# Second segments whose projections, key parts and gather are moved ahead, in an eight-core attention kernel

## The chip, the cores and the metric

The kernel runs as one program on the 8 cores of one Trainium2 chip, each core on two of the sixteen images. The metric is the device time of the slowest core in microseconds (us). Engines are named as in the profile: PE (TensorE), ACT (ScalarE), DVE (VectorE), POOL (GpSimd) and SP (SyncE, which issues DMAs). The cores exchange no data.

## The reference, cut to what matters

An image of 128 channels x 1024 positions goes through a convolutional attention, then as 1024 tokens of 128 channels through four layers of block-sparse attention (two of them followed by a small feed-forward net, FFN), then through a mixture of eight experts. The middle part takes most of the time:

```python
kc = kb.mean(3); vc = vb.mean(3)                 # blocks of C = 4 tokens, 256 blocks, 8 heads of 32
sc = einsum('bhsd,bhnd->bhsn', q, kc) * scale    # every query against every earlier block
pc = msoftmax(sc, cmask)
oc = einsum('bhsn,bhnd->bhsd', pc, vc)
top_idx = top_k(where(not_own, pc, -1.0), 1)[1]  # the best block that isn't the query's own
sk, sv = gathered keys and values of own and best block
of = softmax attention over those 8 tokens
ow = softmax attention over the token and the one before it
o = g0 * oc + g1 * of + g2 * ow                  # gates from x @ Wg
x = x + o @ Wo
```

## The kernel before, in words

**Segments and steps.** A layer of an image is cut into two *segments* of 512 tokens, so a core has 4 layers x 2 images x 2 = 16 segments, numbered 0 to 15. An even one is a *first* segment (`g == 0`, its queries see 128 blocks), an odd one a *second* segment (`g == 1`, 256 blocks, so two *chunks* `c`). A segment holds R = 4 *tiles* of 128 tokens, and a tile two *units* of four heads. PER = 8 units make a segment, UNITS = 128 in all. All engines run the same loop over *steps* `s` = 0 to 127 (`q = s % 8`), each with its own order of work written out by hand, and meet by semaphores. Each engine takes its instructions in the order of the code.

**One unit through the engines.** PE makes the scores of unit s+1 (line 1326); DVE takes their negated maximum (`largest`, line 1777, tile `neg_max` or `neg_last`); ACT exponentiates head by head into `e_tok` (line 1136); PE transposes (line 1397); ACT evacuates as `e_blk`; DVE marks the best block (`candidates`, line 1786); PE sorts out ties with a triangular matrix (lines 1423, 1424); ACT evacuates as `hot`; PE gathers keys and values of the best block by multiplying `hot` with them (`gather`, lines 1360 and 1365); ACT evacuates the values as `v_sel` (line 1197); DVE multiplies keys with queries and sums them (`prod`, line 1794, and `lg`, line 1800). In DVE's order one step is: candidates of s, maximum of s+1, slow work of the step (terms, means, sums), `prod` and `lg` of s-1, reciprocals.

**The weights of a tile.** For each tile DVE gives `smax`, POOL subtracts it (`selection_less`, `ls`, line 1587), ACT exponentiates, DVE sums (line 1826), POOL multiplies with the gates (`gate`, line 1625), DVE takes reciprocals (line 1836), POOL makes the weights and products (`weights`, `terms_of`), DVE adds them (`add_terms`, `o_tok`, line 1849). The reciprocals of tile 3 of a segment fall in step 1 of the next segment, those of tile 0 in step 3, and DVE stands in front of its own reciprocals until POOL has gated.

**The gather in parts.** `gather` has two forms. *Whole*: a float32 matmul for each head against `kv` as it is (line 1360). *Split*: the own chunk's keys and values stand as a high and a low part in `kv_part`, and each head takes two matmuls in the faster float32r form (line 1365). The high part is a copy by ACT (`high`, line 1129), the low part a subtraction by DVE (`low_part`, line 1026); each is made in two halves. Before, first segments gather whole in q = 0 to 3, second ones in q = 0 and 1. `high` is called in q = 1 and 2 at the place between the evacuation of `e_blk` and the exponentials; `low_part` in q = 4, 5 of first and q = 2, 3 of second segments.

**Jobs and places.** The projections that prepare segment k are *jobs* on PE with an evacuation on ACT: `ht` (transposed normalised rows), `qt` (queries), `kc`, `vc` (block means), `qk`, `vg` (queries and keys, values and gates of a tile). Those that finish it are `ot`, `wo` and, with an FFN, `fht`, `ff1`, `ff2`. `HEAD` and `TAIL` give each its step (relative to the segment's first step, or from the next segment's) and one of four *places* in a step: 0 ahead of the transposes, 1 behind the transposes and scores, 2 behind `pv`, 3 behind `hot`. In ACT's order place 1 lies ahead of the exponentials, place 2 between them and `v_sel`, and place 3 behind `hot`. The jobs and the transposes, `pv` and `hot` use four PSUM banks in turn.

**Rows.** `ht` needs the normalised rows `hn_head`, which POOL makes by four instructions (`head_norm`, line 1533), called behind the last tile of the segment two ahead. Behind `terms_of(tile)` POOL's order is `selection_less(tile + 1)`, then the norms, then the next tile's `own_products` (line 1517), `gate` and so on. `own_products` of the next segment's first rows come ahead of the gate of tile 3.

**Warming.** Ahead of `ot`, where PE waits for `o_tok`, `keep_warm` issues 6 or 10 matmuls whose result nobody reads (line 1309; `WARM`), 6 for the tail of a first segment and 10 for that of a second.

FFN tails fall in segments 5 to 8 and 13 to 15 and behind the last one.

## Time and profile before

| what | value |
|---|---|
| median of 3 runs | 1137.21 us (1135.55 to 1144.97) |
| span of the profiled execution, slowest core | 1134.2 us |
| spans of the eight cores | 1125.8 to 1134.2 us |
| busy PE, DVE, ACT, POOL | 1052.4, 872.6, 756.6, 681.0 us |
| steps in this execution | from about 96 to 1021 us |

The page gives the span from the first to the last instruction of the profiled execution and no other time of it; the median of the runs is 3.0 us above that span. A step is read between the starts of two `neg_max` (or `neg_last`) instructions of DVE.

### The profile page before, as it was taken

How to read it: one execution, taken by the hardware profiler on the slowest of the kernel's cores; microseconds unless marked ns; L12 is line 12 of the kernel's file. 1: busy time of each engine (PE TensorE's matmuls, PEld its weight loads, DVE VectorE, ACT ScalarE, POOL GpSimd, SP SyncE). 2: the span in 40 equal slices, each digit the busy share in tenths (PEclk: the TensorE clock that was granted, in tenths of full speed). 3: DMA queues.
4: the chain of work that ended last, by engine and by line, in shares of the span. 5: the costliest groups of instructions: out<-in, count | busy, mean ns of one | idle time of the engine just before them, and what ended most of it. 6: DMA issues, size and time to landing. Idle time of an engine off the chain costs nothing.

```text
span 1134.2 us, 22780 instructions; the slowest of 8 cores (1125.8 to 1134.2 us)
## 1 busy us (share of the span) xinstructions
PE 1052.4 (93%) x7524; PEld 729.8 (64%) x7524; DVE 872.6 (77%) x1801; ACT 756.6 (67%) x2365; POOL 681.0 (60%) x1072
## 2 busy tenths in 40 slices
PE   4988999999999999889998999999999998998898
PEld 2755566766676677567766676667666765665676
DVE  4363778797878887878877887888788876788786
ACT  2345687868786868667776777787768775864343
POOL 2112557586758684958676767685768677576310
PEclk9989999999999999999998999999999998998999
DMA  4000000000000000000000000000000000001000
GB/s 128 1 19 28 1 10 2 11 1 11 1 10 1 30 1 11 1 11 1 7 5 6 25 2 11 5 7 2 10 6 6 2 10 1 30 1 56 1 19 20
DMA packets 8034, 14.53 MB, mean 13 GB/s; under 512 B 1208, under 2 KB 3968, under 8 KB 7792
## 3 DMA queue, kind: packets, MB, share of 16 engines
q1 hardware_dynamic: 7920, 13.08, 3.6%
q8 instruction: 63, 1.03, 0.4%
q14 instruction: 51, 0.42, 0.1%
HBM read 6.80 MB, written 2.10 MB: 8 GB/s over the span
## 4 chain that ended last, share of the span: by engine, by line
PE 39%; DVE 30%; ACT 15%; POOL 9%; issue 7%; DMA 1%; SPq 0%; DVEq 0%; POOLq 0%; ACTq 0%
ACT e_tok L1136 7%; PE ps L1365 6%; DVE neg_max L1777 5%; PE ps L1326 4%; PE ps L1397 4%; DVE hot L1786 3%; DVE prod L1794 3%; DVE lg L1800 3%; DVE o_tok L1849 2%; POOL own_prod L1517 2%; DVE kv_part L1026 2%; ACT v_sel L1197 2%; PE ps L1412 2%; PE ps L1490 2%; DVE lg L1856 2%
## 5 line engine op out<-in xcount | busy, mean ns | idle before, releaser
L1136 ACT ACTIVATE e_tok<-ps,neg_max 128x128 f32<-128x128 f32 (+1 forms) x384 | 156.5, 423 | 102.8 <-DVE neg_max L1777 102.8
L1365 PE MATMUL ps<-kv_part,hot 128*128 128x256 f32 x1152 | 188.4, 306 | 0.0
L1365 PEld LDWEIGHTS ps<-kv_part,hot 128*128 128x128 f32 x1152 | 155.2, 190 | 18.2 <-issue 10.4
L1326 PE MATMUL ps<-k_mean,big_a 32*128 32x256 f32 (+1 forms) x1024 | 153.8, 376 | 4.0 <-ACT e_tok L1136 3.4
L1794 DVE TENSOR_TENSOR prod<-ps,qs 128x512 f32<-128x512 f32 x128 | 87.7, 685 | 81.9 <-ACT v_sel L1197 81.4
L999 POOL TENSOR_TENSOR terms<-v_sel,pt 128x512 f32<-128x512 f32 x126 | 146.9, 1226 | 4.9
L1849 DVE TENSOR_REDUCE o_tok<-terms 128x256 f32<-128x1792 f32 (+1 forms) x64 | 141.2, 2207 | 1.1 <-POOL terms L1553 1.1
L1786 DVE TENSOR_SCALAR hot<-e_blk,e_top 128x512 bf16<-128x512 f32 x192 | 100.9, 534 | 36.9 <-ACT e_blk L1073 34.4
L1073 ACT ACTIVATE e_blk<-ps 128x512 f32<-128x512 f32 x192 | 116.5, 633 | 18.2 <-PE ps L1397 17.1
L1397 PE MATMUL ps<-const,e_tok 128*128 128x128 f32 x768 | 123.9, 284 | 0.9 <-ACT hot L1073 0.3
L1326 PEld LDWEIGHTS ps<-k_mean,big_a 32*128 32x128 f32 x1024 | 77.2, 184 | 53.4 <-issue 41.0
L1073 ACT ACTIVATE hot<-ps 128x512 fp32r<-128x512 f32 x192 | 111.2, 626 | 0.0
L1517 POOL TENSOR_TENSOR own_prod<-qs,kv 128x256 f32<-128x256 f32 (+1 forms) x64 | 105.7, 1662 | 5.8 <-ACT kv L1073 5.8
L1397 PEld LDWEIGHTS ps<-const,e_tok 128*128 128x128 f32 x768 | 84.1, 141 | 37.3 <-ACT hot L1073 13.9
L1360 PE MATMUL ps<-kv,hot 128*128 128x256 f32 x384 | 102.9, 391 | 0.0
L1197 ACT ACTIVATE v_sel<-ps 128x512 f32<-128x512 f32 x128 | 79.3, 620 | 21.5 <-PE ps L1365 13.2
L1777 DVE TENSOR_REDUCE neg_max<-ps 128x4 f32<-128x512 f32 (+1 forms) x96 | 90.9, 947 | 0.8 <-PE ps L1333 0.7
L1800 DVE TENSOR_REDUCE lg<-prod 128x16 f32<-128x512 f32 x128 | 87.8, 686 | 4.4
L1562 POOL TENSOR_TENSOR terms<-kv,pt 128x256 f32<-128x256 f32 (+1 forms) x64 | 89.6, 1401 | 0.1
L1625 POOL TENSOR_TENSOR sums<-sums,gates 128x24 f32<-128x24 f32 x64 | 15.0, 235 | 112.7 <-DVE sums L1826 111.7
L1136 ACT ACTIVATE e_tok<-ps,neg_last 128x256 f32<-128x256 f32 (+1 forms) x128 | 52.1, 421 | 41.8 <-DVE neg_last L1777 41.8
L1136 ACT ACTIVATION_READ_ACCUMULATOR e_tok<-ps,neg_max 128x1 f32 x384 | 79.6, 207 | 0.0
(241 smaller groups left out, 2306.2 us busy)
## 6 DMA issues: line engine op xcount, KB each, us to landing
kv_prev<-kv SPq DMA_DIRECT2D x16, 254.0 KB
w<-nsa_w SPq DMA_DIRECT2D x1, 1050.0 KB
w<-nsa_w SPq DMA_DIRECT2D x2, 525.0 KB, 3.7
kv<-x SPq DMA_DIRECT2D x2, 512.0 KB, 7.0
x_store<-v_sel SPq DMA_DIRECT2D x2, 512.0 KB, 2.6
qs<-x_store SPq DMA_DIRECT2D x2, 512.0 KB, 3.2
own_prod<-moe_w SPq DMA_DIRECT2D x2, 512.0 KB, 4.8
out<-kv SPq DMA_DIRECT2D x4, 256.0 KB, 2.0
```

What stands on the lines that cost most here:

```text
L999: return engine.tensor_tensor(terms[:, u // CH % 2, a * P:(a + 1) * P, 0:R].rearrange("p (h d) j -> p h j d", h=HC), v_sel[:, u % VSLOTS, ...
L1073: ins = nc.scalar.activation(dst, src, func, **kw)
L1136: nc.scalar.activation(e_tok[:, s % 2, h, 0:n], score(s, h), ACT.Exp, bias=max_of(s)[:, h:h + 1], accum_out=sums[:, t, 0, a * HC + h:a * H ...
L1326: last = nc.tensor.matmul(score(u, h), qT[rows, a, t * P:(t + 1) * P], k_mean[rows, seg // G % 2, a, 0:n], start=pair == 0, stop=False)
L1365: last = nc.tensor.matmul(dst, one, kv_part[:, c, part, a * HC + h, :], start=(c == 0 and part == 0), stop=(c == g and part == PARTS - 1))
L1397: last = nc.tensor.transpose(dst[:, h * P:(h + 1) * P], e_tok[:, s % 2, h, c * P:(c + 1) * P], ident)
L1517: nc.gpsimd.tensor_tensor(own_prod[:, slot:slot + n].rearrange("p j (h d) -> p j h d", h=H), q, keys, ALU.mult).then_inc(own_mul, 1)
L1777: nc.vector.tensor_reduce(max_of(u).rearrange("p (k b) -> p k b", k=PAIRS), scores(u), AX.X, ALU.max, negate=True).then_inc(negmax_ready, 1)
L1786: nc.vector.tensor_scalar(hot0[:, c, :], chunks(e_blk, u)[:, c, :], e_top[:, 0:1], None, ALU.is_ge).then_inc(hot0_ready, 1)
L1794: nc.vector.tensor_tensor(prod[:, u % 2], gathers[:, :, :, 0, :], q.unsqueeze(2).broadcast_to([P, HC, R, DH]), ALU.mult).then_inc(kdot_rea ...
L1800: nc.vector.tensor_reduce(lg[:, t, a * HC:(a + 1) * HC, R:2 * R], prod[:, u % 2], AX.X, ALU.add).then_inc(sel_ready, 1)
L1849: nc.vector.tensor_reduce(o_tok[:, r, :], terms[:, tile % 2, :, 0:terms_count(tile)], AX.X, ALU.add).then_inc(o_ready, 1)
```

## The change

1. `HEAD` becomes two lists. First segments keep theirs. For second segments every job moves: `ht` from 4 steps ahead (place 3) to 5 steps ahead (place 1), and the last, `vg 2`, from step 0 of the segment to place 3 of the step before it, so that the projections lie in steps 3 to 7 of the first segment before.
2. `head_norm` for second segments is called behind tile 2 and no longer behind tile 3.
3. Second segments gather split in every unit (`WHOLE_UNITS[1]` = 0). `high` for them is called at the end (place 3) of the step before the segment and of its step 0; `low_part` in q = 0 and 1.
4. The warming matmuls are gone.
5. `ot` moves from place 0 to place 1 of step 4.

```diff
-        TAIL = ((4, 0), (4, 2), (6, 1), (6, 3), (7, 1), (7, 3))
-        HEAD = (((-4, 3), "ht"), ((-3, 1), "qt 0"), ((-3, 2), "qt 1"), ((-2, 2), "kc"), ((-2, 2), "qk 0"),
-                ((-2, 3), "qk 3"), ((-1, 1), "vg 3"), ((-1, 2), "vc"), ((-1, 2), "qk 1"), ((-1, 3), "vg 0"), ((0, 1), "qk 2"),
-                ((0, 2), "vg 1"), ((0, 3), "vg 2"))
+        TAIL = ((4, 1), (4, 2), (6, 1), (6, 3), (7, 1), (7, 3))
+        FIRST_HEAD = (((-4, 3), "ht"), ((-3, 1), "qt 0"), ((-3, 2), "qt 1"), ((-2, 2), "kc"), ((-2, 2), "qk 0"),
+                      ((-2, 3), "qk 3"), ((-1, 1), "vg 3"), ((-1, 2), "vc"), ((-1, 2), "qk 1"), ((-1, 3), "vg 0"), ((0, 1), "qk 2"),
+                      ((0, 2), "vg 1"), ((0, 3), "vg 2"))
+        SECOND_HEAD = (((-5, 1), "ht"), ((-5, 3), "qt 0"), ((-3, 1), "qt 1"), ((-3, 2), "qk 0"), ((-3, 3), "qk 3"), ((-2, 1), "vg 3"),
+                        ((-2, 2), "kc"), ((-2, 2), "qk 1"), ((-2, 3), "vg 0"), ((-1, 1), "qk 2"), ((-1, 2), "vc"), ((-1, 2), "vg 1"),
+                        ((-1, 3), "vg 2"))
+        HEADS = (FIRST_HEAD, SECOND_HEAD)
...
-            for (n, place), job in HEAD:
+            for (n, place), job in HEADS[k % G]:
...
-        WARM = (6, 10)
-
-        WHOLE_UNITS = (2 * CH, CH)
+
+        WHOLE_UNITS = (2 * CH, 0)
+        LOW_STEP = (2 * CH, 0)
...
-                        if now and q in (1, 2):
+                        if now and g == 0 and q in (1, 2):
                             high(seg, q - 1)
...
                         evacuate_all(s, 3)
+                        if now and q in (0, PER - 1) and (s + 1) // PER % G == 1:
+                            high((s + 1) // PER, (q + 1) % PER)
...
-                            if n == 0:
-                                keep_warm(bank, WARM[g])
...
-                        if r == R - 1:
-                            if seg and has_ffn(seg - 1) and seg - 1 + GROUPS < SEGS:
-                                norm("head", seg - 1 + GROUPS)
-                            if seg + G < SEGS:
-                                head_norm(seg + G)
+                        if r == R - 1 and seg and has_ffn(seg - 1) and seg - 1 + GROUPS < SEGS:
+                            norm("head", seg - 1 + GROUPS)
+                        if r == R - 1 - seg % G and seg + G < SEGS:
+                            head_norm(seg + G)
...
-                            if WHOLE_UNITS[seg % G] <= q < WHOLE_UNITS[seg % G] + CH:
-                                low_part(dve, nc.vector, seg, q - WHOLE_UNITS[seg % G], low_ready)
+                            if LOW_STEP[seg % G] <= q < LOW_STEP[seg % G] + CH:
+                                low_part(dve, nc.vector, seg, q - LOW_STEP[seg % G], low_ready)
```

## Rows read from the trace of the kernel before

**Rows 1.** The page: its span, and the chain that ended last by engine.

```profile
span 1134.2 us, 22780 instructions; the slowest of 8 cores (1125.8 to 1134.2 us)
...
PE 39%; DVE 30%; ACT 15%; POOL 9%; issue 7%; DMA 1%; SPq 0%; DVEq 0%; POOLq 0%; ACTq 0%
```

**Rows 2.** Windows (busy by engine, PE clock), segments 10 and 11.

```profile
679.00:730.20 51.20, 47.97 (x358) 32.99 (x354) 42.20 (x80) 37.27 (x133) 37.33 (x62) 1.00 0.02 7
730.20:790.70 60.50, 59.49 (x480) 41.67 (x484) 50.18 (x85) 47.56 (x148) 39.46 (x62) 1.00 0.02 6
```

**Rows 3.** Windows of single steps, from one maximum to the next.

```profile
692.20:697.28 5.08, 4.60 (x34) 2.95 (x34) 4.97 (x8) 4.54 (x16) 3.51 (x7) 1.00 0.00 0
...
703.87:710.64 6.77, 6.12 (x45) 3.58 (x46) 5.16 (x9) 4.87 (x17) 6.27 (x11) 1.00 0.01 4
...
744.85:751.60 6.75, 6.75 (x58) 4.75 (x53) 6.10 (x10) 5.94 (x18) 4.23 (x10) 1.00 0.01 4
...
758.89:767.03 8.14, 8.09 (x64) 5.37 (x67) 7.51 (x12) 6.15 (x19) 7.56 (x13) 1.00 0.01 2
```

**Rows 4.** Timeline of POOL behind tile 2 of segment 9.

```profile
691.70 0.30 POOL L1587 TENSOR_TENSOR ls<-lg,smax 128x64 f32<-128x64 f32 x1 [1.47 <-ACT e_blk L1073]
691.95 2.15 POOL L1517 TENSOR_TENSOR own_prod<-qs,kv 128x256 f32<-128x256 f32 x2
...
695.36 0.23 POOL L1625 TENSOR_TENSOR sums<-sums,gates 128x24 f32<-128x24 f32 x1
```

**Rows 5.** Timeline: reciprocals with their waits, the row makers, FFN segment 6 last.

```profile
696.58 0.29 DVE L1836 RECIPROCAL inverse<-sums 128x24 f32<-128x24 f32 x1
...
704.98 3.13 POOL L1533 TENSOR_SCALAR hn_head<-xa,mv,rstd 128x128 f32<-128x128 f32 x4
...
710.12 0.30 DVE L1836 RECIPROCAL inverse<-sums 128x24 f32<-128x24 f32 x1 [1.58 <-POOL sums L1625]
...
467.83 0.30 DVE L1836 RECIPROCAL inverse<-sums 128x24 f32<-128x24 f32 x1 [3.02 <-POOL sums L1625]
```

**Rows 6.** Timeline of ACT and DVE in the first steps of segment 11.

```profile
736.02 1.18 ACT L1073 ACTIVATE e_blk<-ps 128x512 f32<-128x512 f32 x2
...
736.83 1.00 DVE L1786 TENSOR_SCALAR hot<-e_blk,e_top 128x512 bf16<-128x512 f32 x2
...
744.12 1.17 ACT L1129 ACTIVATE kv_part<-kv 128x1024 fp32r<-128x1024 f32 x1
...
746.10 0.47 ACT L1136 ACTIVATE e_tok<-ps,neg_max 128x256 f32<-128x256 f32 x1 [0.81 <-DVE neg_max L1777]
```

**Rows 7.** DVE in step 1 of segment 11, and all low parts.

```profile
745.98 2.27 DVE L1849 TENSOR_REDUCE o_tok<-terms 128x256 f32<-128x2048 f32 x1
...
748.86 0.69 DVE L1794 TENSOR_TENSOR prod<-ps,qs 128x512 f32<-128x512 f32 x1 [0.27 <-ACT v_sel L1197]
...
L1026 DVE TENSOR_TENSOR kv_part<-kv,kv_part x32: 1204/1218/1610, 128.6 to 998.8; 128x1024 fp32r<-128x1024 f32 x32
```

**Rows 8.** PE around `ot` in step 4 of segment 11, and its next transposes.

```profile
761.30 1.46 PE L1309 MATMUL ps<-maskb,identb 128*128 128x512 bf16 x6
...
762.61 1.09 PE L1281 MATMUL ps<-const,o_tok 128*128 128x128 f32 x8
...
772.24 0.60 PE L1397 MATMUL ps<-const,e_tok 128*128 128x128 f32 x4
```

**Rows 9.** Groups by line (busy us, mean ns): gathers, split and whole.

```profile
L1365 PE MATMUL ps<-kv_part,hot 128*128 128x256 f32 x1152 | 188.4, 306 | 0.0
...
L1360 PE MATMUL ps<-kv,hot 128*128 128x256 f32 x384 | 102.9, 391 | 0.0
```

**Rows 10.** POOL's products beside a low part, and in segment 10.

```profile
752.77 3.19 POOL L999 TENSOR_TENSOR terms<-v_sel,pt 128x512 f32<-128x512 f32 x2
...
699.08 2.15 POOL L999 TENSOR_TENSOR terms<-v_sel,pt 128x512 f32<-128x512 f32 x2
```

**Rows 11.** Windows of PE alone (busy, granted clock), segment 6.

```profile
480.00:488.00 8.00, 5.72 (x31) 0.79 0.00 1
```

## The prediction

> **What bounds the kernel now.** I read the page's chain first: PE holds 39% of it, DVE 30, ACT 15 and POOL 9 [rows 1]. No engine is the bound throughout, so a gain or a loss counts only in the step where that engine is late. I therefore took the starts of DVE's maxima as the clock of the steps. A plain first segment takes 51.2 us, a plain second one 60.5, 111.7 a pair [rows 2]; almost all of the kernel's time repeats this pattern eight times, with FFN work added in some.
>
> The shortest step of a first segment takes 5.08 us, the one behind step 1 of a second segment 6.75 [rows 3]. In those the cycle is: maximum, exponentials on ACT, v_sel, products and sums on DVE, candidates, next maximum. It crosses ACT and DVE, so whatever is put between the maximum and v_sel on ACT, or between v_sel's products and the next maximum on either, is paid in full, and DVE's slow work is free only as far as it ends before v_sel. Longer steps have a second cause. In the step of 6.77 us the reader is to see DVE standing 1.58 us before its reciprocals [rows 3, 5]: POOL has made rows for 3.13 us and then the own products before it gates. In the step of 8.14 PE is busy for 8.09 and stays full until step 1 of the next first segment [rows 3]; the full second segment has PE at 59.49 of 60.50, the first at 47.97 of 51.20 [rows 2]. So PE bounds the last half of a second segment, and DVE, ACT and POOL by turns the rest.
>
> **The change part by part.** All terms are changes to the profiled span of 1134.2 us, and are put on the median, 3.0 above it.
>
> *Rows behind tile 2.* POOL makes the rows of seven second segments (3, 5, ... 15) in 3.13 us each [rows 5]. Behind tile 2 the call stands behind selection_less and ahead of the next iteration. There POOL has no gap: ls ends at 692.0, own products start at 691.95 (starts overlap ends a little), and the gate of tile 3 comes at 695.36 with no wait named [rows 4]. Queued behind the rows are thus two or three own products, the block total and the gate; DVE waits for the gate in its reciprocals. The gate moves to 698.49; with its own 0.23 and the hop DVE goes on at about 698.8. Without it DVE started them at 696.58, itself unhindered [rows 5]. The step grows by 2.2 us, in the shortest step of all, where everything is on the cycle. 7 x 2.2 = +15.4. Below, I bound it by 0 (if own products had slack I don't see) and 3.13 each.
>
> *Rows gone from behind tile 3.* The stall of 1.58 in step 3 goes, in five plain first segments; I count 1.5. In segments 6 and 8 it was 3.02 [rows 5], as a norm also stands there; the norm stays, so 2.7. That is -7.5 and -5.4, -12.9 together. What is late next in that step is DVE itself, whose 5.16 busy us [rows 3] are near the 5.08 of the shortest step. So moving the rows gives +2.5 by itself: the stall doesn't go, it moves two steps ahead and grows.
>
> *The copy of the high part.* It costs ACT 1.17 at most [rows 6], about 1.0 where pipelined. Before, in q = 1 and 2, it lay ahead of the exponentials, where ACT waited for DVE's maximum anyway: the wait of 0.81 behind it is what is left of its cover [rows 6]. Now it stands behind hot and ahead of the next e_blk. In the step before a second segment's second maximum e_blk ends at 737.20, and the two candidates, from 736.83, take 1.00 in place of twice a half at once, the second starting just behind that end [rows 6]: no slack. Queued behind the copy are pvt and both e_blk, and DVE waits for these. I take 0.9 of 1.0, 8 x 0.9 = +7.2. The second half, in step 0, takes the place of the evacuations of vg 1 and vg 2 that leave this step; between 0 and 1.0 I take 0.2, 8 x 0.2 = +1.6.
>
> *The low part.* In step 0 it falls in a wait of DVE. In step 1 it stands behind the sum of terms: 745.98 + 2.27 + 1.22 + 0.2 for the small sum = 749.67, where prod began at 748.86 after a wait of 0.27 [rows 7]. So +0.8, 8 x 0.8 = +6.4. It leaves q = 2 and 3. In q = 2 DVE was late before v_sel by some 0.35 (bounds 0 and 1.2, its length): 8 x -0.35 = -2.8. In q = 3 PE is the bound and its going is free. Beside a low part POOL's two products took 3.19 us instead of 2.15 [rows 10]; this burden moves with it to a place where POOL waits.
>
> *Split gather.* A whole matmul is two records of 102.9/384 = 0.268 us, two split ones take 2 x 188.4/1152 = 0.327; four heads save 0.84 a unit, two units a second segment [rows 9]. That is 13.4 us of PE in all. It falls in steps 1 and 2 of second segments, where ACT and DVE make the cycle. Taken at nothing; what hides the gain is the 6.75 us cycle; bound -13.4.
>
> *Jobs of second heads.* Three (qk 2, vg 1, vg 2) leave step 0 of the second segment, the others move 1 to 2 steps earlier in the first one, where PE has 3 us of room [rows 2]. None adds to place 2 of a step. Taken at nothing, besides the above. SP's loads for second segments start a step sooner and hide as before.
>
> *Warming and ot.* In step 4 of second segments six warming matmuls take 1.46 and ot follows at 762.61 [rows 8]. With ot behind the transposes, these can start as soon as the exponentials end, ahead of o_tok. But wo then waits for ot's evacuation, which stands behind both e_blk, and only behind wo comes the gather; carrying that through, the next transposes (772.24 [rows 8]) come 0.7 earlier, with bounds 0 and 1.46. 8 x -0.7 = -5.6. In first segments the same order makes wo, and the gather behind it, late, where PE was waiting with its warming: between 0 and ot's 1.09 [rows 8] I take +0.4, 7 x 0.4 = +2.8.
>
> *Clock.* Without the warming PE stands longer in first segments. In this trace a poorly filled stretch of segment 6 is followed by a granted clock of 0.79 over 8 us [rows 11], which is 3.4 us at 1.2 instead of 2.4 GHz: 1.7 us of PE work lost. Most of this hides in steps where PE has room; between 0 and 8 x 1.7 = 13.6 I take +2.
>
> Sum: 15.4 - 12.9 + 7.2 + 1.6 + 6.4 - 2.8 - 5.6 + 2.8 + 2 = +14.1 us, 1148.3 of span, **1151.3 us** for the median.
>
> **The rivals.**
>
> *The moved work hides and the kernel gets faster.* One mechanism: PE's queue, not ACT and DVE, times the whole pair, so that the losses of steps 0 to 2 fall into waits. It has its place in the first four steps of each segment and decides from the point at which e_blk and the gate have over 1 us of slack. Then the gains alone stand: -12.9 - 2.8 - 5.6 = -21.3, 1116 us. For it speaks PE at 93% in second segments and more; against it the missing waits in rows 4 and 6.
>
> *Given back.* The stall behind tile 2 holds, but ACT and the low part cost half of what I say and split gathers win half a microsecond in a second segment's two steps: 14.1 - 7.6 - 4 = +2.5, 1140 us; up to 1% slower belongs here. For it: PE is shown busy for all 6.75 us of the step behind step 1 [rows 3].
>
> *The clock becomes the bound.* With a gap of over 2 us behind the candidates of step 2 (PE has done its gather and waits for exponentials that wait for the late reciprocals), and another in step 4 where ten warming matmuls stood, each first segment drops to 1.2 GHz, at 1.7 to 3.4 us of lost work. If steps 3 to 5 then run by PE: 14.1 - 2 + 7 x 2.5 = +29.6, 1167 us. Speaking for it: rows 11. Against it: PE has room there. The Trainium skill, TensorE: Matmul & The Clock Gate, Part 1 on the HAM clock gate, says that the chip gates the array's clock by how busy it has lately been, with half rate for idle. By that rule every first segment would drop and this rival's time would hold; the trace agrees for segment 6, and doesn't show a plain segment without warming.
>
> *The change does nothing of note* (a new order that PE's own full queue hides in both directions) is part of the second.
>
> **How the numbers follow.** About 1% of the time, 11.4 us, is what a measurement here can tell from no change. Forecast (1144 to 1160) 0.55; given back (1129 to 1148, with no net effect) 0.23; faster, 1116, 0.12; clock, 1160 to 1172, 0.10. The forecast's lower quarter lies within 1%, so: faster by over 1% 0.12, within 0.27, slower 0.61. The range 1129 to 1169 leaves out the faster case and the end of the clock case. The unknown costs at their ends (the stall at 3.13 each gives +6.6, at 0 -15.4) stay inside.
>
> **What would show it.** Right: the step behind step 1 of first segments at about 7.3 us, with DVE waiting 2 us for the gate right behind hn_head and own products; the step behind step 3 at about 5.3 with no such wait; the steps behind 7, 0 and 1 at second segments' heads longer by 0.9, 0.2 and 0.8, e_blk behind kv_part's copy; step 4 of second segments shorter. Wrong: POOL idle ahead of tile 3's gate, or e_blk waiting for PE and not for the copy. Granted clock below 1.00 in plain first segments would move the time to the clock rival. The prediction fails most easily by the sign of small terms counted eight times: 0.9 us less in a pair's sum is 7 us.

## The result, and the profile after

The changed kernel takes 1190.1 us (median of 4 runs, 1186.8 to 1202.1) against 1136.4 before on the same chip: ratio 1.046, 95% interval 1.039 to 1.053. The forecast was 1151.3 with a range of 1129 to 1169, so the loss is some 53 us and not 14. (In the run of 1202.1 the four cores of one die show a granted clock of 0.89 to 0.90; such slow runs are in the medians and left out of the ratios, here and below.)

First the page of the kernel after: span, granted clock in 40 slices, and the chain by engine.

```profile
span 1185.0 us, 22540 instructions; the slowest of 8 cores (1178.5 to 1185.0 us)
...
PEclk9988889898989899979998898989898989899899
...
PE 46%; DVE 18%; ACT 14%; POOL 9%; issue 7%; DMA 5%; SPq 0%; ACTq 0%; DVEq 0%; POOLq 0%
```

PE's share of the chain has grown from 39 to 46% [rows 1], and its clock row shows 8s and a 7 all along. That invites one reading, "the clock is the loss", and half of the experiments below are there to test it.

I call *stretch n* of a segment the time from the n-th of its maxima to the next; the four steps of [rows 3] are stretches 2 and 4 of segment 10 and stretches 2 and 4 of segment 11. The windows below begin and end 0.12 us ahead of the maxima's starts, which leaves the lengths as they are. The windows of segments 10 and 11, whole, and then by stretch (columns: window and its length, busy us and count of each engine, granted clock, DMA share, GB/s):

```profile
704.76:759.41 54.65, 50.53 (x355) 35.65 (x354) 42.84 (x80) 39.20 (x139) 37.22 (x62) 0.94 0.03 8
759.41:824.45 65.04, 59.52 (x463) 41.54 (x466) 52.74 (x85) 46.44 (x141) 39.12 (x62) 0.92 0.01 4
...
718.01:725.04 7.03, 6.55 (x45) 4.42 (x41) 4.90 (x8) 5.11 (x16) 6.46 (x11) 1.00 0.00 0
...
731.62:738.46 6.84, 6.84 (x32) 4.74 (x32) 5.34 (x9) 4.49 (x16) 4.18 (x11) 0.74 0.00 1
738.46:746.43 7.97, 7.50 (x59) 5.30 (x58) 6.92 (x18) 4.34 (x14) 4.99 (x6) 1.00 0.01 2
759.41:769.64 10.23, 8.36 (x69) 5.67 (x68) 7.68 (x10) 7.29 (x24) 4.08 (x9) 1.00 0.04 15
769.64:778.22 8.58, 5.73 (x27) 2.92 (x31) 6.41 (x9) 5.70 (x16) 5.64 (x6) 0.68 0.01 3
778.22:786.52 8.30, 8.30 (x60) 6.13 (x56) 7.14 (x10) 5.18 (x16) 2.67 (x9) 0.71 0.00 1
...
792.83:799.67 6.84, 6.49 (x59) 4.65 (x56) 6.41 (x10) 5.08 (x17) 6.42 (x11) 1.00 0.01 2
799.67:808.91 9.24, 8.98 (x81) 7.16 (x79) 6.41 (x17) 6.52 (x17) 5.57 (x10) 1.00 0.01 2
```

The stretches of the kernel before that these need beside [rows 3]: stretch 5 of segment 10, and 0, 1 and 5 of segment 11.

```profile
710.52:717.12 6.60, 6.60 (x45) 5.15 (x45) 6.46 (x18) 3.93 (x13) 5.88 (x10) 1.00 0.00 0
730.08:737.63 7.55, 6.95 (x50) 4.85 (x49) 5.96 (x10) 6.22 (x23) 1.37 (x5) 1.00 0.06 17
737.63:744.72 7.09, 6.73 (x63) 4.21 (x65) 3.87 (x8) 6.39 (x22) 5.37 (x8) 1.00 0.05 21
...
766.91:775.07 8.16, 8.16 (x74) 6.56 (x70) 6.40 (x17) 5.42 (x15) 5.32 (x9) 1.00 0.00 0
```

The plain first segment grew by 3.4 us (51.2 to 54.65): stretch 2 by 1.95, stretch 5 by 1.4. The plain second one grew by 4.5 (60.5 to 65.04): stretch 0 by 2.7, stretches 1 and 2 by 1.5 each, stretch 5 by 1.1, with 1.3 given back in stretch 4 and 1.0 in stretch 3 (6.31 for 7.29).

Stretch 2 of the first segment is 7.03 us, near the forecast's 7.3. POOL, then DVE, of the kernel after:

```profile
717.91 3.31 POOL L1537 TENSOR_SCALAR hn_head<-xa,mv,rstd 128x128 f32<-128x128 f32 x4
721.19 1.97 POOL L1521 TENSOR_TENSOR own_prod<-qs,kv 128x256 f32<-128x256 f32 x2
...
724.36 0.24 POOL L1629 TENSOR_TENSOR sums<-sums,gates 128x24 f32<-128x24 f32 x1
...
724.63 0.30 DVE L1839 RECIPROCAL inverse<-sums 128x24 f32<-128x24 f32 x1 [2.04 <-POOL sums L1629]
```

The reader is to see the rows ahead of the own products and the gate, and DVE standing 2.04 us for the gate, where it stood for nothing before [rows 4, 5]. Stretches 0 and 1 of the second segment are not as forecast. In the kernel before, POOL's products came behind the two candidates, which end at 737.83 [rows 6]:

```profile
738.38 2.15 POOL L999 TENSOR_TENSOR terms<-v_sel,pt 128x512 f32<-128x512 f32 x2
```

ACT, DVE, POOL and PE of the kernel after there:

```profile
765.20 1.06 ACT L1133 ACTIVATE kv_part<-kv 128x1024 fp32r<-128x1024 f32 x1
...
766.42 1.08 ACT L1077 ACTIVATE e_blk<-ps 128x512 f32<-128x512 f32 x2
...
767.12 2.72 DVE L1789 TENSOR_SCALAR hot<-e_blk,e_top 128x512 bf16<-128x512 f32 x2 [1.20 <-ACT e_blk L1077]
...
767.14 2.42 POOL L1003 TENSOR_TENSOR terms<-v_sel,pt 128x512 f32<-128x512 f32 x2
...
773.08 1.09 PE L1401 MATMUL ps<-const,e_tok 128*128 128x128 f32 x4 [2.50 <-ACT e_tok L1140]
...
776.21 2.21 DVE L1789 TENSOR_SCALAR hot<-e_blk,e_top 128x512 bf16<-128x512 f32 x2 [0.54 <-ACT e_blk L1077]
...
776.01 2.13 POOL L1521 TENSOR_TENSOR own_prod<-qs,kv 128x256 f32<-128x256 f32 x2
```

The copy (765.20) delays both e_blk by 1.06 us. That much was forecast. But the delay also pushes the two candidates from just ahead of POOL's products to just beside them, and there they take 2.72 us where they took 1.00 [rows 6]. In stretch 1 it happens again, beside the own products: 2.21. Behind the first delay PE waits 2.50 us, and its next transposes run at half clock (1.09 for four; 0.66 before the fall).

### The profile page after: what moved, and what is told of

Same layout as the page of the kernel before. It is cut to its first block, busy times and chain, and to the rows that moved or that the text cites. A ratio compares the mean times of both kernels' runs of the same rounds, so it can differ in the third digit from the quotient of the medians.

```text
span 1185.0 us, 22540 instructions; the slowest of 8 cores (1178.5 to 1185.0 us)
## 1 busy us (share of the span) xinstructions
PE 1062.5 (90%) x7396; PEld 740.9 (63%) x7396; DVE 895.9 (76%) x1801; ACT 761.7 (64%) x2365; POOL 674.7 (57%) x1072
## 4 chain that ended last, share of the span: by engine, by line
PE 46%; DVE 18%; ACT 14%; POOL 9%; issue 7%; DMA 5%; SPq 0%; ACTq 0%; DVEq 0%; POOLq 0%
PE ps L1330 7%; ACT e_tok L1140 6%; PE ps L1369 6%; PE ps L1401 6%; DMA kv_prev<-kv 4%; DVE neg_max L1780 4%; PE ps L1364 3%; DVE hot L1789 3%; PE ps L1290 3%; POOL own_prod L1521 2%; DVE prod L1797 2%; PE ps L1337 2%; PE ps L1416 2%; DVE o_tok L1852 2%; PE ps L1494 2%
## 5 line engine op out<-in xcount | busy, mean ns | idle before, releaser
L1369 PE MATMUL ps<-kv_part,hot 128*128 128x256 f32 x1280 | 195.3, 307 | 0.3 <-DVE prod L1797 0.3
L1369 PEld LDWEIGHTS ps<-kv_part,hot 128*128 128x128 f32 x1280 | 173.5, 202 | 15.3 <-issue 12.2
L1330 PE MATMUL ps<-k_mean,big_a 32*128 32x256 f32 (+1 forms) x1024 | 166.6, 404 | 14.7 <-ACT e_tok L1140 14.1
L1789 DVE TENSOR_SCALAR hot<-e_blk,e_top 128x512 bf16<-128x512 f32 x192 | 114.0, 603 | 59.2 <-ACT e_blk L1077 56.5
L1401 PE MATMUL ps<-const,e_tok 128*128 128x128 f32 x768 | 133.0, 299 | 21.0 <-ACT e_tok L1140 20.4
L1330 PEld LDWEIGHTS ps<-k_mean,big_a 32*128 32x128 f32 x1024 | 82.8, 197 | 69.4 <-issue 47.2
L1201 ACT ACTIVATE v_sel<-ps 128x512 f32<-128x512 f32 x128 | 78.9, 616 | 51.2 <-PE ps L1369 28.3
L1521 POOL TENSOR_TENSOR own_prod<-qs,kv 128x256 f32<-128x256 f32 (+1 forms) x64 | 100.0, 1573 | 5.8 <-ACT kv L1077 5.8
L1416 PE MATMUL ps<-e_blk,vc 128*32 128x128 f32 x1536 | 73.8, 298 | 6.5 <-ACT e_blk L1077 6.5
L1591 POOL TENSOR_TENSOR ls<-lg,smax 128x64 f32<-128x64 f32 x64 | 21.4, 335 | 102.3 <-DVE smax L1825 102.3
L1428 PE MATMUL ps<-hot,trib 128*128 128x512 bf16 x192 | 75.4, 393 | 4.5 <-DVE hot L1789 4.3
```

The source lines that it names most:

```text
L1330: last = nc.tensor.matmul(score(u, h), qT[rows, a, t * P:(t + 1) * P], k_mean[rows, seg // G % 2, a, 0:n], start=pair == 0, stop=False)
L1369: last = nc.tensor.matmul(dst, one, kv_part[:, c, part, a * HC + h, :], start=(c == 0 and part == 0), stop=(c == g and part == PARTS - 1))
L1401: last = nc.tensor.transpose(dst[:, h * P:(h + 1) * P], e_tok[:, s % 2, h, c * P:(c + 1) * P], ident)
L1416: last = nc.tensor.matmul(dst[h * DH:(h + 1) * DH, 0:P], vc[:, lo:lo + DH], chunks(e_blk, s)[:, c, h * P:(h + 1) * P], start=(c == 0), sto ...
L1521: nc.gpsimd.tensor_tensor(own_prod[:, slot:slot + n].rearrange("p j (h d) -> p j h d", h=H), q, keys, ALU.mult).then_inc(own_mul, 1)
L1789: nc.vector.tensor_scalar(hot0[:, c, :], chunks(e_blk, u)[:, c, :], e_top[:, 0:1], None, ALU.is_ge).then_inc(hot0_ready, 1)
```

## The experiments

All are timed against the kernel before on the same chip; "ratio" is to it, with its 95% interval. The chips differ from one group of runs to another, so runs of different groups are best compared by their ratios. 1% is 11.4 us.

| label | what differs | median us | ratio |
|---|---|---|---|
| warm_back | change, warming restored | 1205.7 | 1.061 (1.059 to 1.063) |
| gaps_filled | change, warming, fillers in three gaps | 1212.9 | 1.066 (1.064 to 1.068) |
| gaps_only | change, fillers alone | 1194.1 | 1.050 (1.047 to 1.054) |
| copies_hidden | change, copies ahead of exponentials | 1153.9 | 1.012 (1.008 to 1.015) |
| second_whole | change, second segments gather as before | 1161.6 | 1.022 (1.019 to 1.024) |
| one_input | change, one POOL product leaves its weights out | 1178.6 | 1.035 (1.032 to 1.038) |
| hidden_ot0 | copies_hidden, ot at place 0 | 1165.4 | 1.026 (1.024 to 1.028) |
| hidden_ot0_warm | the same with warming | 1177.1 | 1.031 (1.026 to 1.036) |
| rows_alone | before, rows behind tile 2 | 1169.4 | 1.029 (1.027 to 1.032) |
| rows_alone_filled | the same, fillers in the gap | 1163.1 | 1.020 (1.018 to 1.022) |
| rows_mid | before, rows behind the gate | 1152.8 | 1.011 (1.009 to 1.013) |
| ot_alone | before, ot at place 1, no warming | 1155.9 | 1.012 (1.007 to 1.017) |
| mid_split | change's split and jobs, hidden copies, rows behind the gate, ot at place 0 with warming | 1140.6 | 1.001 (0.998 to 1.004) |
| mid_split_ot1 | the same, ot as in the change | 1146.5 | 1.007 (1.003 to 1.011) |
| tile3_split | split, jobs, hidden copies; the rest as before | 1139.8 | 1.002 (1.000 to 1.004) |
| tile3_split_early | the same, copies as in the change | 1168.8 | 1.028 (1.024 to 1.032) |
| early_filled | the same, fillers in the gaps | 1174.9 | 1.035 (1.032 to 1.038) |

Lengths of segments, worked out from the starts of the maxima of each run's profile, as a mean over the eight cores; "plain first" are segments 2, 4, 10 and 12, "plain second" 1, 3 and 11, "other" those with FFN or transfer work beside them, 6, 8 and 14, and 5, 7, 9 and 13:

| kernel | plain first | plain second | other first | other second |
|---|---|---|---|---|
| before | 51.3 | 60.6 | 59.1 | 63.1 |
| after | 54.0 | 64.6 | 62.1 | 66.7 |
| copies_hidden | 53.6 | 59.7 | 60.7 | 63.2 |
| gaps_only | 52.9 | 64.9 | 60.8 | 67.2 |
| rows_alone | 55.1 | 61.1 | 63.0 | 63.8 |
| rows_alone_filled | 54.1 | 60.6 | 62.1 | 63.7 |
| tile3_split | 51.4 | 60.0 | 59.6 | 63.5 |
| tile3_split_early | 51.3 | 64.5 | 59.4 | 66.6 |
| early_filled | 51.3 | 64.9 | 59.4 | 67.0 |

**Is it the clock? warm_back, gaps_filled, gaps_only.**

```
 elif name == "ot":
+    if n == 0:
+        keep_warm(bank, WARM[g])
```

> The changed kernel with the 6 and 10 matmuls of warming put back ahead of ot. Theory A (the missing warming lets TensorE's clock fall): the granted clock of the slowest core goes from 0.93 back to above 0.95 and the time from 1190 to about 1165. Theory B (the clock falls in gaps that lie two or more steps away from ot, in step 2 of first segments and in steps 0 and 1 of second ones, so warming in step 4 can't reach them): granted clock within 0.01 of 0.93, and the time 1190 plus what the matmuls themselves take, 0 to 10 us more.

Measured 1205.7: theory A is out. The granted clock of the eight cores rose from 0.924 to 0.936 to 0.941 to 0.947 and the time by 15 us, which is more than theory B allowed too (10 us). At place 1 no wait of PE for o_tok stands ahead of ot, so the warming covers nothing and is simply work.

```
 if now:
+    if s % PER == (3, 1)[g] and s > PER:
+        keep_warm(free(("e", s, 0)), (7, 10)[g])
...
+    if s % PER == 0 and g:
+        keep_warm(free(("pv", s, 0)), 5)
```

> The changed kernel with the warming back and, besides, matmuls on constants in the three gaps ahead of the clock's falls: 7 at the head of step 3 of first segments, 5 ahead of the compressed values in step 0 and 10 at the head of step 1 of second segments. Each fall lasted 6.8 us (first) and 10.2 us (second) at half clock. Theory A (the clock carries most of the loss, the delays alone are small): granted clock near 0.98, time 1190 - 8 x (3 to 5) = about 1155. Theory B (the delays carry it and the clock runs in their shadow): clock near 0.98 as well, but the time not below 1180.

> The changed kernel with the fillers of gaps_filled (7 at the head of step 3 of first, 5 in step 0 and 10 at the head of step 1 of second segments) and without any warming ahead of ot. Theory M (held candidates, copies and the rows behind tile 2 are the loss; the clock's falls add 1 to 2 us a pair on top): granted clock near 0.97, steps 0 and 1 of second segments still 10.2 and 8.6 us, time 1175 to 1183. Theory A (the clock carries most): 1160 or less.

gaps_filled took 1212.9 with clocks of 0.962 to 0.983, gaps_only (no warming) 1194.1 with 0.955 to 0.967. Theory B held, though the fillers and the warming cost 23 us, which it didn't foresee; theory M gave the clock too much, it said 1175 to 1183. Here are stretches 4 and 5 of segment 10 and 0 to 2 of segment 11 of gaps_only, and segment 11 whole:

```profile
739.61:745.06 5.45, 4.39 (x29) 2.64 (x27) 5.33 (x9) 4.33 (x17) 3.54 (x8) 1.00 0.01 2
745.06:752.66 7.60, 7.12 (x56) 4.95 (x55) 6.67 (x18) 4.19 (x14) 5.58 (x9) 1.00 0.01 2
765.62:775.84 10.22, 9.41 (x74) 6.14 (x73) 7.68 (x10) 7.28 (x24) 4.07 (x9) 1.00 0.04 16
775.84:784.42 8.58, 7.13 (x54) 4.04 (x55) 6.51 (x9) 5.58 (x16) 5.64 (x6) 1.00 0.00 1
784.42:791.28 6.86, 5.06 (x45) 3.21 (x47) 6.83 (x10) 4.95 (x16) 1.86 (x6) 1.00 0.01 2
...
765.62:829.57 63.95, 58.56 (x478) 40.03 (x481) 52.79 (x85) 46.04 (x141) 38.77 (x62) 1.00 0.01 4
```

At full clock stretches 0 and 1 last 10.22 and 8.58 as before the fillers; only stretch 2 gives 1.4 back. So the fall behind the late exponentials is a follower of the delay. Stretch 4 of the first segment is 5.45 us where the change had 6.84 at clock 0.74: there the fall did cost. By the second table the fillers make first segments 1.1 to 1.3 us shorter and second ones 0.3 to 0.5 longer; the time did not fall (1.050 against 1.046), with the cores spread over 1173 to 1191 us.

**The copies. copies_hidden, second_whole, one_input.**

```
-if now and g == 0 and q in (1, 2):
-    high(seg, q - 1)
+if now and q in ((1, 2), (0, 1))[g]:
+    high(seg, q - 1 + g)
...
-if now and q in (0, PER - 1) and (s + 1) // PER % G == 1:
-    high((s + 1) // PER, (q + 1) % PER)
```

> The changed kernel with the two high copies of a second segment moved to steps 0 and 1 of that segment, behind the evacuation of e and ahead of the exponentials, where a first segment has its own. Theory C (ScalarE's copy ahead of e_blk, and the candidates that it shifts beside GpSimd's terms so that they take 2.72 us instead of 1.00 us for two, are the loss of the first steps, and the clock's fall of 10.2 us hangs on them): step 0 of segment 11 goes from 10.2 us to about 7.6 us, the fall at its second step is gone, and the time is 1190 - 8 x (2.7 + 1.5) = about 1157. Theory A' (only the copy's own 0.9 us is given back, the exponentials are late instead): 1183 to 1190.

Measured 1153.9, as theory C said. This one move gives back 36 of the 53 us by the medians, 39 by the ratios. Of copies_hidden, stretches 0 and 1 of segment 11, then DVE's candidates, ACT's copy and POOL's products:

```profile
742.75:750.11 7.36, 6.60 (x56) 4.50 (x59) 5.96 (x10) 6.64 (x24) 1.37 (x5) 1.00 0.06 22
750.11:756.96 6.85, 5.54 (x42) 3.00 (x33) 5.53 (x9) 6.01 (x17) 6.32 (x8) 0.89 0.00 1
...
749.32 1.00 DVE L1787 TENSOR_SCALAR hot<-e_blk,e_top 128x512 bf16<-128x512 f32 x2
...
749.47 1.18 ACT L1133 ACTIVATE kv_part<-kv 128x1024 fp32r<-128x1024 f32 x1
...
750.87 3.12 POOL L1003 TENSOR_TENSOR terms<-v_sel,pt 128x512 f32<-128x512 f32 x2
```

The candidates are done before POOL comes, and POOL's products are slow now (3.12), since the low part runs beside them, but there nobody waits for them. One part of the expectation missed: a fall of the clock is still there, a stretch later.

```
-WHOLE_UNITS = (2 * CH, 0)
-LOW_STEP = (2 * CH, 0)
+WHOLE_UNITS = (2 * CH, CH)
+LOW_STEP = (2 * CH, CH)
```
(and `high` in q = 1 and 2 for both kinds of segment)

> The changed kernel with the whole gather of the first two units of second segments, its copies in steps 1 and 2 and its low parts in steps 2 and 3, as before; jobs, rows, places of ot and missing warming stay changed. Theory C (the split and its early copies cost steps 0 to 2 of second segments 5.7 us and give back 1 us in step 3): 1190 - 8 x 4.5 = about 1154. Theory D (the jobs and rows moved behind tile 2, not the split, make the loss): 1180 to 1190.

Measured 1161.6, between theories C and D and nearer to C. The split with hidden copies is better than the whole gather by 1.0% here.

```
 def values_times_weights(engine, u):
+    if g == 0 and r == 2:
+        return engine.tensor_scalar(terms..., v_sel..., 0.25, None, ALU.mult)
```

> The changed kernel in which GpSimd's two L1003 products for tile 2 of first segments (the ones that run in step 0 of second segments) are a product with the constant 0.25 in place of the weights, so that the instruction reads one tensor instead of two; this leaves the weights out of that term. Theory E (VectorE's comparison and a GpSimd instruction with two inputs get in each other's way at the buffers' ports, 2.72 us for the two candidates instead of 1.00): candidates at 767 us take about 1.0 us again, step 0 of segment 11 about 8.5 us instead of 10.2, time about 1190 - 8 x 1.7 = 1176 or, with the clock's fall behind it gone too, 1165. Theory F (any GpSimd instruction there holds VectorE, or something else makes the candidates late): candidates stay above 2 us and the time at 1185 to 1190.

The edit leaves the weights out of that term. Measured 1178.6, as theory E said. The candidates and POOL's instructions in one_input:

```profile
766.29 1.32 DVE L1793 TENSOR_SCALAR hot<-e_blk,e_top 128x512 bf16<-128x512 f32 x2 [1.20 <-ACT e_blk L1081]
...
766.33 4.17 POOL L1004 TENSOR_SCALAR terms<-v_sel 128x512 f32<-128x512 f32 x2
```

1.32 us in place of 2.72, with the same copy ahead of them and the same start; stretch 0 is 8.83 in place of 10.23, and 1.4 x 8 = 11 us is what the time gave. So of stretch 0's loss of 2.7 us about half is the held candidates and the rest the copy. Stretch 1, untouched, still has 8.60. POOL's instructions take 4.17 us here; no run shows this form with nothing beside it, so the record doesn't tell how much of that is the form and how much VectorE.

**By themselves: tile3_split, tile3_split_early, early_filled.** The heads, split and hidden copies on the kernel before's rows, ot and warming:

```
-SECOND_HEAD = (((-5, 1), "ht"), ((-5, 3), "qt 0"), ((-3, 1), "qt 1"), ...
+SECOND_HEAD = (((-4, 3), "ht"), ((-3, 1), "qt 0"), ((-3, 1), "qt 1"), ...
-if r == R - 1 - seg % G and seg + G < SEGS:
+if r == R - 1 and seg + G < SEGS:
     head_norm(seg + G)
```
(and TAIL from (4, 0) with warming; the other two differ in the copies and the fillers as above)

> The split gather throughout with the copies hidden in steps 0 and 1 of second segments and the second heads finished in the step ahead; rows behind tile 3, ht at step 4, ot at place 0 and the warming as in the kernel before. Theory K (split and jobs are a small gain once nothing stands ahead of e_blk and no rows behind tile 2): second segments 59.6 us instead of 60.5, first ones unchanged at 51.3, time 1137 - 8 x 0.9 = about 1130. Rival (the clock falls at other places and eats it): 1137 or more.

> tile3_split with the two high copies at the ends of step 7 and step 0, as the change has them. Theory C (the copy ahead of e_blk shifts the candidates beside GpSimd's terms; it needs nothing else of the change): step 0 of second segments 2.7 us longer, the candidates there 2.7 us instead of 1.0, and 25 to 35 us more than tile3_split. Rival (it costs that only together with the rows behind tile 2): at most 8 us more, the copies' own 0.9 us each.

> tile3_split_early (1169 us) with 5 matmuls on constants in step 0 and 10 at the head of step 1 of second segments. Theory M: steps 0 and 1 still 10.2 and 8.6 us, only what follows at half clock is given back: 1160 to 1167. Theory A: the copies are harmless once the clock holds, 1140 to 1150.

tile3_split_early against tile3_split is the cleanest pair: the copies alone cost 2.6%, 29 us, with no other part of the change there. Now stretches 0 and 1 and the whole of segment 11, of tile3_split_early and then of early_filled:

```profile
752.53:762.71 10.18, 8.47 (x66) 5.83 (x65) 7.65 (x10) 7.27 (x24) 4.03 (x9) 0.91 0.06 21
762.71:771.29 8.58, 7.14 (x44) 3.91 (x44) 6.51 (x9) 5.58 (x16) 5.63 (x6) 0.70 0.00 1
...
752.53:816.72 64.19, 60.86 (x470) 42.37 (x472) 53.68 (x85) 46.15 (x141) 39.01 (x62) 0.92 0.01 4
```

```profile
755.42:765.64 10.22, 8.70 (x65) 5.70 (x64) 7.69 (x10) 6.75 (x23) 4.07 (x9) 1.00 0.04 16
765.64:774.23 8.59, 7.15 (x54) 4.05 (x55) 6.52 (x9) 5.58 (x16) 5.65 (x6) 1.00 0.01 3
...
755.42:819.65 64.23, 59.15 (x475) 40.23 (x478) 53.68 (x85) 45.51 (x140) 39.03 (x62) 1.00 0.01 4
```

The clock goes from 0.92 to 1.00 over the segment and its length from 64.19 to 64.23. Over all cores plain second segments take 64.5 and 64.9 us (second table). Here the fall costs nothing that shows, unless the fillers cost just as much as they give back; theories M and A both gave it too much.

tile3_split itself was expected at 1130 and shows no difference from before. Its steps are shorter where expected, but the cores disagree, 1123.4 to 1141.1 us against 1125.8 to 1134.2. Segments 9 and 11 on its fastest core, then on its slowest:

```profile
606.25:670.93 64.68, 61.95 (x490) 43.70 (x491) 53.90 (x96) 47.14 (x142) 39.80 (x63) 0.95 0.04 11
722.23:781.81 59.58, 56.44 (x470) 39.20 (x472) 50.94 (x85) 46.01 (x141) 38.93 (x62) 1.00 0.01 5
```

```profile
616.01:682.79 66.78, 63.44 (x484) 44.85 (x491) 53.98 (x95) 47.07 (x142) 39.73 (x63) 0.92 0.03 10
734.04:795.24 61.20, 58.42 (x463) 41.32 (x471) 51.77 (x85) 46.09 (x141) 39.00 (x62) 0.94 0.01 5
```

The same instructions are 2.1 and 1.6 us longer on the core whose clock fell; the gain of 0.9 us a second segment is lost there, on the core that sets the time. Of the 1.6 us in segment 11, stretch 2 has the most: on the slowest core it takes 8.65 us at clock 0.70, where mid_split has 6.85 at 1.00, behind a stretch 1 of the same length (6.86 and 6.82). So a fall is not free everywhere. No run with fillers tests this one.

**The rows. rows_alone, rows_alone_filled, rows_mid.**

```
-if seg + G < SEGS:
+if r == R - 1 - seg % G and seg + G < SEGS:
     head_norm(seg + G)
```

> The kernel before with one edit: the rows of second segments made behind tile 2 instead of behind tile 3. The prediction's first two terms: step 2 to 3 of first segments 2.2 us longer, the step that waited for the rows 1.5 us (plain) or 2.7 us (with a transfer layer) shorter, together +2.5 us on 1137. Rival: the step that should give the time back is held by another wait and gives nothing, +15, so 1152.

> rows_alone (1169 us) with 7 matmuls on constants at the head of step 3 of first segments, where TensorE waits 1.7 us for the exponentials that the rows behind tile 2 made late. Theory I (the rows' own stall is 2 us a pair, and the rest of the 32 us comes from the clock's fall that the wait sets off, so that the gathers of step 3 take 3.57 us instead of 1.99): granted clock back near 0.98, time 1137 + 8 x 2 = about 1150. Rival (the clock only follows, the rest of the loss is order): above 1163.

rows_alone took 1169.4, worse than the rival. PE of rows_alone in step 3 of segment 10:

```profile
717.01 0.80 PE L1326 MATMUL ps<-k_mean,big_a 32*128 32x128 f32 x4 [1.67 <-ACT e_tok L1136]
...
720.64 3.57 PE L1360 MATMUL ps<-kv,hot 128*128 128x256 f32 x8
```

PE waits 1.67 us for the late exponentials, the clock falls to 1.2 GHz, and the gather takes 3.57 us; at full clock the same eight records took 1.99. With the wait filled the ratio goes from 1.029 to 1.020: about 11 of the 33 us were the clock, and 22 remain where theory I had 13; 1163.1 us lies at the bound of its rival. The difference is in stretch 4, and a little in stretch 5 (6.84 for 6.60). Stretch 4 is 7.43 us in rows_alone_filled at clock 1.00, where it was 6.77 [rows 3] and where the forecast wanted 5.3. POOL and DVE of rows_alone_filled at its end:

```profile
729.02 2.38 POOL L999 TENSOR_TENSOR terms<-v_sel,pt 128x512 f32<-128x512 f32 x2
...
729.16 1.26 DVE L1788 TENSOR_SCALAR hot<-e_blk,e_top 128x512 bf16<-128x512 f32 x1 [1.37 <-ACT e_blk L1073]
```

It looks like the collision of the second segments once more. Without the rows in its way POOL reaches its products sooner, and the candidate beside them takes 1.26 us; in rows_mid, below, it takes 0.61. The 0.65 between them is nearly all of the difference between 7.43 and 6.77. The run hidden_ot0 has the same pair in stretch 4 of segment 10 (a candidate of 1.19 us, 0.21 us behind the start of POOL's products) and 7.42 us. The added 1.95, 0.66 and 0.24 us of stretches 2, 4 and 5, eight times, are 23 us, and 22 were measured. This is read from the traces; no run takes the collision out by itself.

```
 weights(tile)
+if r == 0 and G <= seg + 1 < SEGS:
+    head_norm(seg + 1)
```
(and not behind tile 3)

> The kernel before with one edit: each segment's rows are made between the weights and the terms of the next segment's tile 0, where GpSimd has the gate behind it, instead of behind tile 3 ahead of that gate. Theory H (the rows cost time only by standing ahead of a gate that VectorE's reciprocal waits for): the waits of 1.6 us (plain) and 3.0 us (transfer) for the sums are gone, nothing is late in step 2, and the time is 1137 - 8 x 1.5 = about 1125 or less. Rival (the terms and o_tok come later instead, or TensorE's work of 6.8 us in that step is the floor): 1134 to 1142.

This is the experiment on the forecast's -12.9. DVE's reciprocals in rows_mid, POOL's rows, the next candidate, and stretch 4:

```profile
714.27 0.29 DVE L1836 RECIPROCAL inverse<-sums 128x24 f32<-128x24 f32 x1
...
715.81 3.89 POOL L1533 TENSOR_SCALAR hn_head<-xa,mv,rstd 128x128 f32<-128x128 f32 x4
...
715.92 0.61 DVE L1786 TENSOR_SCALAR hot<-e_blk,e_top 128x512 bf16<-128x512 f32 x1 [1.36 <-ACT e_blk L1073]
...
709.56:716.33 6.77, 6.00 (x44) 3.47 (x44) 5.37 (x9) 4.87 (x17) 4.68 (x11) 1.00 0.00 1
```

The wait of 1.58 us [rows 5] is gone, and the stretch is 6.77 us long to the hundredth: DVE now waits 1.36 us for e_blk. Two waits ended there at almost the same time, and one of them was taken out. The kernel was 12 us slower on top, beyond the rival's 1142; of that 0.7 us a first segment is stretch 5 (7.26 for 6.60), and half-clock falls take part, but I did not separate them.

**ot and the rest. ot_alone, hidden_ot0, hidden_ot0_warm, mid_split, mid_split_ot1.**

```
-TAIL = ((4, 0), (4, 2), ...
+TAIL = ((4, 1), (4, 2), ...
```
(with the warming left out in ot_alone; the reverse edit in hidden_ot0)

> The kernel before with one edit: ot at place 1 of step 4 and no warming. The prediction's term for it: -0.7 us in second and +0.4 us in first segments, together -3 us, 1134. Theory J, from copies_hidden against hidden_ot0: with place 0 worse by 11 us there, place 1 should be worth 5 to 10 us here as well, 1127 to 1132. Rival (without the early rows o_tok is late and the clock falls): above 1145.

> The changed kernel with the copies hidden (as in copies_hidden, 1154 us) and ot back at place 0 of step 4, still without warming. Theory G (ot behind the exponentials at place 1 is evacuated late, wo behind it waits, and step 4 to 5 is 1.3 us longer in first and 1.1 us in second segments): 1154 - 8 x 2.4 = 1135. Rival (without warming ot at place 0 leaves TensorE idle for o_tok and the clock falls): 1150 to 1160.

> As hidden_ot0 with the 6 and 10 matmuls of warming ahead of ot. Theory G: 1135 to 1140, no better than without, since the matmuls fill a wait. Rival (the clock falls without them): 10 us or more faster than hidden_ot0, with the granted clock 0.01 to 0.02 higher.

ot_alone took 1155.9, hidden_ot0 1165.4: ot at place 1 is bad on the kernel before (1.2%, some 14 us), yet the better place once the rows are early (copies_hidden 1.012, hidden_ot0 1.026). I expected the second with the wrong sign, and the first then too. What decides is what holds stretch 4. In ot_alone it is 6.76 us, as before: DVE waits 1.57 us for POOL's gate behind the rows, so the earlier transposes give nothing, and stretch 5 grows from 6.60 to 7.46. With rows gone and ot at place 1 stretch 4 falls to 5.45 and stretch 5 rises to 7.60 (gaps_only above): 13.05 for the two, against 6.77 + 6.60 = 13.37. With ot at place 0 they are 7.42 + 6.84 in hidden_ot0, with the collision shown above. So the 5.3 us that the forecast wanted for stretch 4 are reached only when both go, the rows ahead of the gate and ot ahead of the transposes: 5.45 in gaps_only, 5.10 in mid_split_ot1, and then stretch 5 takes most or all of it back. Warming gave hidden_ot0 nothing back (1.031 against 1.026, with intervals that touch).

> A combination: split gather throughout with the copies hidden in steps 0 and 1, second heads' keys and values finished in the step ahead, ht at step 4, ot at place 0 with warming, and all rows made between the weights and the terms of tile 0. If the gains are as the steps show (no delay in step 2, -1.3 us in step 4 by the rows, -1.0 us in step 3 of second segments by the low parts): 1137 - 8 x (1.5 + 1.0) = about 1117. Rival (the head squeezed into fewer steps delays ScalarE's exponentials): 1135 or more.

> mid_split with ot at place 1 and no warming, as the change has it; against copies_hidden only the rows and ht lie elsewhere. Theory L (the rows behind tile 2 are what is left of the loss, ot is not): 1154 - 8 x 2 = 1138 or less, step 4 of first segments 5.5 us and step 5 about 7.6 us. Rival (ot at place 1 without warming costs by itself, as ot_alone's 1156 says): 1150 or more.

mid_split has tile3_split's heads and copies and rows_mid's rows; at 1140.6 it is level with before, not 1117. mid_split_ot1 is 0.5% faster than copies_hidden by the ratios, but the intervals overlap (1.003 to 1.011 and 1.008 to 1.015), so that the place of the rows is part of what copies_hidden has left is likely and not shown by this pair; it is 0.7% slower than before. None of these versions beat the kernel before.

## Why the prediction was wrong

The sign and the order of the places were right, the size not: +14 said, +53 measured. Term by term:

**Rows behind tile 2, +2.2 a pair.** Right as a stall: DVE's wait 2.04 us, stretch 2 longer by 1.95. What it sets off was not in the sum: 11 us by the clock (rows_alone against rows_alone_filled).

**Rows gone from behind tile 3, -12.9.** Wrong, and by its reason. I said that what is late next in that step is DVE itself. It is PE's chain: o_tok, ot, transposes, e_blk. rows_mid removed the stall of 1.58 and moved nothing. I had taken a wait that DVE can afford for one on the path. With rows gone to tile 2 and ot left at place 0 the step even grew, to 7.43, since a candidate then falls beside POOL's products. In the change ot moves too, and the step could reach 5.45 (gaps_only); in the change itself it was 6.84 at clock 0.74. The two terms together were +2.5 in the forecast and +33 in rows_alone.

**The copy of the high part, +0.9 and +0.2 a pair.** This is the step that failed most. The mechanism was named (e_blk behind the copy, no slack for the candidates), and the copy's own delay was about right; but I didn't ask what would run beside the candidates when they come 1 us later. Measured: +2.7 in stretch 0 and +1.5 in stretch 1, 29 us by tile3_split_early against tile3_split, where the forecast had 8.8. The row with the answer stood in my own list: beside a low part POOL's two products took 3.19 us instead of 2.15 [rows 10]. I read it as POOL's burden and not as something that works both ways.

**The low part, +0.8 and -0.35; the split gather, 0; the jobs, 0.** The low part costs nothing visible: in copies_hidden stretch 1 is 6.85, with 7.09 before. The three together, with hidden copies, make a plain second segment 0.9 us shorter on a core whose clock held (59.58 against 60.5 in [rows 2]); the forecast had +0.45 for them.

**Warming and ot, -0.7 and +0.4.** Off in size: ot_alone cost some 14 us where this term with the clock's made about 1 less. In second segments it gave back little; in first ones stretch 4 gave nothing in ot_alone and stretch 5 grew, and with early rows stretch 5 took most of what stretch 4 gave.

**Clock, +2, and the clock rival at 1167.** The falls came, 0.93 granted against 0.98, in the first of the two places the rival named and in the second segments as well; in step 4, without warming, gaps_only shows no fall. As an explanation it fails for the copies: filled to 1.00 the segment is as long. In first segments it has a part (stretch 4, 6.84 against 5.45). By the Trainium skill, TensorE: Matmul & The Clock Gate, Part 1 on the clock gate, keeping the array fed keeps the clock; the trace agrees (gaps_only 1.00 through segment 11, 0.92 in the change). The time is another matter: of four pairs with and without fillers (the change, warm_back, rows_alone, tile3_split_early) only rows_alone got faster.

The sum of parts: early copies 36 to 39 us (copies_hidden). The other 13 to 17 are in the first segments: 53.6 there against 51.3 (second table), from the rows behind tile 2 with the falls behind them, and from ot. How they divide between rows and ot stays open, since the two act on each other: the same edit of ot has opposite signs with and without early rows.

## What to carry to other kernels

Before counting a wait as a gain, follow the other engine's chain to the same point: if the step keeps its length with the wait taken out by another route, the wait was slack. When an edit shifts an instruction by a microsecond, list what will run beside it on VectorE and GpSimd, and move small copies into a wait of their own engine. An instruction that comes earlier needs the same list: the rows' departure brought GpSimd's products forward onto a comparison. A fallen clock in the profile of a slower kernel is first of all a sign of gaps; fill them once and see whether the steps shorten before calling it the cause.

## What the runs showed of the hardware

VectorE's comparison of two 128x512 blocks took 1.00 us alone, 2.72 us beside two products of GpSimd with two inputs, and 2.21 us beside GpSimd's own_prod; with an instruction of one input beside it 1.32 us, and then GpSimd's two took 4.17 us in place of 2.42. One comparison that started 0.11 us behind an instruction of GpSimd with one input (the rows of rows_mid) took 0.61 us; beside products with two inputs, started 0.14 and 0.21 us behind them, single comparisons took 1.26 and 1.19 (rows_alone_filled, hidden_ot0). Beside VectorE's subtraction of the low part, also with two inputs, GpSimd's two took 3.12 (copies_hidden). In the change the comparisons end at 769.84, 0.28 us behind GpSimd's second product (769.56). The Trainium skill, SBUF — State Buffer, section "SBUF: two separate sides", says that the two engines share a port pair, which an instruction of GpSimd, or one of VectorE in a mode that uses two ports or with two inputs in SBUF, holds for its whole length if it starts first, while the other blocks. The trace agrees in part: beside GpSimd's products the comparison ends just behind a product, but by less than the 0.50 us that one takes alone, and with starts 0.02 us apart it can't tell who came first. Behind the rows' instruction with one input the comparison did not block, and there the measurement decides.

Filler matmuls in a wait of TensorE held its clock at 1.00 through a whole segment of 64 us, with no effect on its length (early_filled); ahead of work that somebody waits for, 16 of them a pair cost 15 us (warm_back).
